# Two of sixteen high halves on VectorE, and z1 scaled four chunks at a time, in a graph network kernel

### What is the reference?

```python
def gcn_layer(adj, x, w):
    return relu(adj @ (x @ w))

h = maximum(layernorm(x), 0)                    # x: 2048 x 256, adj: 2048 x 2048, float32
z = h
for W in (W1, W2, W3, W4, W5, W6):              # 256-128-128-64-128-128-256
    z = gcn_layer(adj, z, W)
x = x + z
h = maximum(layernorm(x), 0)
adj_norm = d[:, None] * (adj + eye) * d[None, :]   # d = rowsum(adj + eye) ** -0.5
return x + relu(adj_norm @ h @ W7)
```

### What does the change do?

VectorE computes scale and high half of blocks 5 and 9, which GpSimd and ScalarE did. GpSimd's next scale (blocks 6 and 10) first waits for VectorE's, as the scales are counted by one semaphore. The last three scalings of z1 are one instruction each instead of four, with the deviations broadcast along the chunk.

```diff
+        HIGH_BY_DVE = (5, 9)
+
+        def act_highs(c):
+            return sum(k not in HIGH_BY_DVE for k in range(c + 1))
...
             def column_scale(c):                       # on GpSimd
 
+                if c - 1 in HIGH_BY_DVE:
+                    pool.wait_ge(a_scale, c)
...
             for c in range(NC - 4):
-                column_scale(c)
+                if c not in HIGH_BY_DVE:
+                    column_scale(c)
...
-                high_halves(c)                         # on ScalarE
+                if c not in HIGH_BY_DVE:
+                    high_halves(c)
...
                 dve.wait_ge(z1_mm, p + 1)              # z1_scaled, on VectorE
+                if p >= 3:
+                    nc.vector.tensor_tensor(z1_h[a // (2 * CG)][:, a % (2 * CG):a % (2 * CG) + CG, :],
+                                            work[:, 3, :].rearrange("p (c n) -> p c n", c=CG),
+                                            rstd[:, a:b].unsqueeze(2).to_broadcast([P, CG, P]),
+                                            ALU.mult).then_inc(z1_ready, 1)
+                    return
...
                 nc.vector.reciprocal(ascale[:, c], ainv[:, c]).then_inc(a_scale, 1)   # column_scale, on VectorE
+                dve.wait_ge(a_scale, c.stop)
...
+            def high_by_dve(c):
+
+                column_scale(c)
+                dve.wait_ge(z1_mm, c // CG + 3)
+                step(nc.vector.tensor_scalar(at_hi[:, c, :], ring[:, c % CG, :], ascale[:, c:c + 1], None, ALU.mult))
+
             def low_halves(c):
 
-                dve.wait_ge(a_hi, c + 1)
+                dve.wait_ge(a_hi, act_highs(c))
...
                     z1_scaled(3)                       # the loop over the blocks, on VectorE
+                if c in HIGH_BY_DVE:
+                    high_by_dve(c)
                 low_halves(c)
```

### Where does the old version spend its time?

One profiled execution on the slowest core, in us unless ns is written; L12 is line 12 of the kernel. 1 busy time (PEld: TensorE's weight loads), 2 busy tenths in 40 slices (PEclk: granted clock), 3 DMA queues, 4 the chain that ended last, 5 costly groups with the idle time before them and its releaser, 6 DMA issues.

```text
span 365.5 us, 4942 instructions
## 1 busy us (share of the span) xinstructions
PE 359.1 (98%) x1864; PEld 178.9 (49%) x1864; DVE 172.1 (47%) x388; ACT 145.0 (40%) x172; POOL 40.6 (11%) x90
## 2 busy tenths in 40 slices
PE   7999999999999999999999999999999999999995
PEld 7554545355444444444544444544554555545552
DVE  2688888699522154454360531156756510500102
ACT  2899898961334565545610000123142120200101
POOL 2435744000000000000003001011101000000000
PEclk9999999999999999999999999999999999999999
DMA  7996757524166546535000000000000010010101
GB/s 239 387 323 256 262 206 248 234 59 152 79 231 230 212 178 234 183 119 224 2 0 0 0 0 3 0 2 0 1 0 2 0 57 2 0 59 0 57 2 57
DMA packets 10931, 39.30 MB, mean 108 GB/s; under 512 B 1056, under 2 KB 6688, under 8 KB 6944
## 3 DMA queue, kind: packets, MB, share of 16 engines
q1 hardware_dynamic: 10912, 39.03, 30.2%
HBM read 36.93 MB, written 2.10 MB: 107 GB/s over the span
## 4 chain that ended last, share of the span: by engine, by line
PE 91%; ACT 3%; DMA 2%; issue 2%; DVE 2%; POOL 0%; POOLq 0%; DVEq 0%; ACTq 0%; SPq 0%
PE acc L1108 19%; PE acc L1110 19%; PE acc L1109 19%; PE acc L1056 10%; PE acc L1134 8%; PE acc L1139 4%; DMA ring<-in_adj_t 2%; PE work L1050 1%; PE work L1023 1%; ACT at_hi L402 1%; ACT at_lo L395 1%; PE acc L1151 1%; PE work L1158 1%; PE work L1159 1%; PE work L1160 1%
## 5 line engine op out<-in xcount | busy, mean ns | idle before, releaser
L1108 PE MATMUL acc<-at_lo,z_hi 128*128 128x512 f16 (+1 forms) x256 | 97.0, 379 | 0.0
L1109 PE MATMUL acc<-at_hi,z_lo 128*128 128x512 f16 (+1 forms) x256 | 97.0, 379 | 0.0
L1110 PE MATMUL acc<-at_hi,z_hi 128*128 128x512 f16 (+1 forms) x256 | 97.0, 379 | 0.0
L626 DVE SCALAR_TENSOR_TENSOR at_lo<-ring,ascale,at_hi 128x2048 f16<-128x2048 f32 x16 | 37.6, 2348 | 8.2 <-ACT at_hi L402 8.0
L1110 PEld LDWEIGHTS acc<-at_hi,z_hi 128*128 128x128 f16 x256 | 25.1, 98 | 30.2
L1108 PEld LDWEIGHTS acc<-at_lo,z_hi 128*128 128x128 f16 x256 | 25.1, 98 | 28.3 <-issue 0.4
L1109 PEld LDWEIGHTS acc<-at_hi,z_lo 128*128 128x128 f16 x256 | 25.1, 98 | 28.0
L402 ACT ACTIVATE at_hi<-ring,ascale 128x2048 f16<-128x2048 f32 x16 | 31.7, 1987 | 0.5 <-POOL ascale L347 0.5
L1134 PE MATMUL acc<-at_hi,z_hi 128*128 128x512 f16 x128 | 31.2, 380 | 0.0
L450 ACT ACTIVATE ring<-ring 128x2048 f32<-128x2048 f32 x16 | 30.4, 1901 | 0.1
L1056 PE MATMUL acc<-ring,z_lo 128*128 128x512 f32 x64 | 29.3, 597 | 0.1
(11 more groups left out here) (227 smaller groups left out, 412.5 us busy)
## 6 DMA issues: line engine op xcount, KB each, us to landing
ring<-in_adj SPq DMA_DIRECT2D x16, 1024.0 KB, 4.9
ring<-in_adj_t SPq DMA_DIRECT2D x15, 1024.0 KB, 4.8
xs<-in_x SPq DMA_DIRECT2D x3, 512.0 KB, 10.8
out<-xs SPq DMA_DIRECT2D x3, 512.0 KB, 2.9
ring<-in_adj_t SPq DMA_DIRECT2D x2, 512.0 KB, 5.9
xs<-in_x SPq DMA_DIRECT2D x2, 256.0 KB, 4.8
tabrow<-tab_rows SPq DMA_DIRECT2D x4, 128.0 KB, 4.7
w7s<-in_L_gnn_W SPq DMA_DIRECT2D x1, 256.0 KB, 4.2
```

The source lines that it names most:

```text
L626: nc.vector.scalar_tensor_tensor(out=at_lo[:, c, :], in0=ring[:, c % CG, :], scalar=ascale[:, c:c + 1], in1=at_hi[:, c, :], op0=ALU.mult, ...
L1108: nc.tensor.matmul(out_, zh, b, start=first, stop=False)
L1109: nc.tensor.matmul(out_, zl, a, start=False, stop=False)
L1110: return nc.tensor.matmul(out_, zh, a, start=False, stop=last)
```

### How fast was the old version?

| what | value |
|---|---|
| time, median of 3 runs | 368.77 us (367.89 to 368.95) |
| the profiled execution's own time | 367.31 us |
| its span in the profile | 365.5 us |
| busy over the span: PE, DVE, ACT, POOL | 98%, 47%, 40%, 11% |
| granted TensorE clock | 1.00 |
| DVE busy in 20:30, 30:40, 40:50, 50:60 us | 7.26, 9.93, 7.94, 9.02 us |
| ACT busy in the same | 9.99, 10.00, 8.62, 9.52 us |
| one high half on ACT (L402), one row sum (L395) | 1.99, 1.90 us |
| one low half on DVE (L626) | 2.35 us |
| one evacuation of 128 x 512 from PSUM on DVE (L652) | 0.69 us |
| one scale of a block on DVE (L609, L610, L612) | 0.14, 0.15, 0.16 us |
| idle time of DVE between its pieces of work, 37 to 60 us | 0.38, 1.63 and 0.84 us |
| chain of waits: DMA ring<-in_adj_t | start 60.37, 7.21 us |
| eight matmul records of a block (L1056), back to back | 3.44 us |

### What was expected?

The prediction took TensorE, fed through four ring slots, to bound the kernel where the change acts. TensorE 2 us later from VectorE's added work, plus some 2 us of handover, summed to 4.2 us: 373.0 us, range 370.0 to 376.5.

### Did it help?

Run time went up by 1.6%.

| | before | after |
|---|---|---|
| time, median of 6 runs each | 368.86 us (367.39 to 369.92) | 374.64 us (373.13 to 376.1) |
| ratio to before, 95% interval | | 1.0158 (1.0129 to 1.0187) |
| span of the profiled execution | 365.5 us | 372.5 us |

The change costs 5.8 us by the medians, and the two traces lie 7.0 us apart. All of that is there by the time TensorE begins the second layer: its first float16 product starts at 82.59 us before and at 89.57 after. From there on both spans last 283 us.

The account below looks back on a forecast made before the run.

Parts of the forecast that it names:

- TensorE bounds the stage: First-stage products on TensorE follow almost without a gap, so a faster ScalarE gives back about 1 us at most.
- VectorE gets 5.4 us of high halves and scale steps: Blocks 5 and 9 on VectorE: 2.2 us per high half plus 0.5 us of scale steps, 5.4 us for both.
- saves 1.3 by scaling z1 in one instruction: Three z1 scalings on VectorE fall from 1.12 to about 0.69 us: 1.3 us back, leaving net 4.1 us added.
- Blocks 9 and 10 about 3 us later, TensorE 2 us later: Net 4.1 us against 2.9 us VectorE idle; chained halves delay blocks 3 us, TensorE 2 us, having 1 us to spare.
- The handover: GpSimd awaits VectorE's scale, then its step takes 2.12 us instead of 0.19; ScalarE's high halves 6, 10 wait some 2 us.
- The path named: TensorE's four ring slots reload only after VectorE's low halves; block 14's reload, ending at 67.63 us, leaves no slack.
- The other side: VectorE's high half at twice the rate, GpSimd not held, wait before block 15 gone: 368.0 us; faster given 0.04.

### Why was the prediction right, and which of its terms were mis-sized?

The forecast was 373.0 us (370.0 to 376.5), slower; measured were 374.64 us, 1.6% above the kernel before.

**The main cause.** Each block needs a scale, then its high half, which ScalarE writes, then its low half, which VectorE writes. The change makes GpSimd wait for VectorE's scale of blocks 5 and 9 before it starts that of blocks 6 and 10. GpSimd's instructions, 0.19 us each when nothing stands in their way, then run beside VectorE's long passes and end only with them: 1.28 and 2.33 us. ScalarE's high halves 6 and 10 stood waiting for 4.46 and 4.70 us, and TensorE, which had waited 0.1 us ahead of these products before, waited 6.2 us. With GpSimd making all scales again, and the two high halves left on VectorE, the kernel took 369.87 us against 369.04, a ratio of 1.0017 (0.9993 to 1.0042). With GpSimd's wait alone taken out, and VectorE still making two scales, it took 370.91 us against 368.55: the wait carries about 3.1 of the 5.8 us (1.7 to 4.5). Most of the rest goes to the scale steps on VectorE: these two kernels differ only in who makes scales 5 and 9, and by 0.57%, about 2.1 us (0.8 to 3.4); their traces lie 1.2 us apart.

**TensorE bounds the stage, so a relieved ScalarE gives back about 1 us at most.** Nothing measured speaks against it. ScalarE's busy time fell by 4.0 us and the kernel did not gain from it in any variant.

**VectorE gets 5.4 us of high halves and scale steps and saves 1.3 by scaling z1 in one instruction, net 4.1.** The first number was too large. A high half was put at 2.2 us, by scaling up four passes over 256 elements each, 1.14 us together. It took 1.29. One short pass is 0.285 us; from there to 2048 elements is 1.0 us for 1792 elements, 0.56 ns each. By this estimate, which takes the two forms of pass as alike, about half of each short pass was a fixed cost, and the scaling counted it eight times. The net is 3.6 - 1.3 = 2.3 us, which is also what VectorE's busy time rose by, from 172.1 to 174.4 us. The Trainium skill, "VectorE: DVE Perf Modes", section "The perf-mode tier table (the rule you actually need)", lists a float32 pass of this kind over 2048 elements in SBUF at 1227 ns, twice the rate of a two-input pass; the trace agrees, with 1.29 us against 2.35 for the two-input low half. The z1 scaling was sized rightly, 0.68 us for a forecast of 0.69. By itself it changed nothing (368.87 us against 369.04), since in the kernel before TensorE never waited for it.

**Blocks 9 and 10 about 3 us later, TensorE 2 us later by this work.** Near, and partly by luck. With VectorE making two scales and two high halves, and GpSimd free of the wait, the kernel took 0.74% more than before, about 2.7 us. In its trace VectorE started low half 4 at 35.51 us, against 34.77 before, and ended low half 10 at 63.20, against 60.29: of the 2.9 us, 0.7 were there ahead of the added work and 2.2 came with it. Two errors of the forecast worked against each other. It put the added work 1.8 us too high, and it took three z1 scalings off the work between blocks 4 and 10, where only one of them, 0.44 us, lies. Counted rightly the work in that stretch is 3.2 us, and about 1 us of it went into VectorE's idle time.

**The handover, GpSimd's wait for VectorE's scale, costs some 2 us more.** The mechanism was right, the size too low: about 3.1 us by the two ratios, though their intervals reach down to 1.7. The forecast counted one held instruction of 2.12 us; in the run two were held for each scale, by the high half and then by the low half. That GpSimd is held, and not merely slow, was shown by letting VectorE wait until the scale of block 6 was there: all five instructions then took 0.19 us. How the 3.1 us divide between the wait itself and the held instructions is open: that kernel took 374.09 us against 369.04, not clearly faster than the changed one; in it VectorE waited 1.43 us at each of the two blocks, the next scale was held instead, and TensorE's clock fell. The Trainium skill, "SBUF — State Buffer", section "SBUF: two separate sides", says that VectorE and GpSimd share a pair of SBUF ports, and that a GpSimd instruction, or a VectorE one in a two-port mode or (against a GpSimd instruction that reads SBUF) with two inputs in SBUF, holds the pair to its end while the other engine blocks. The trace agrees: GpSimd's held instructions ended 0.04 and 0.06 us after VectorE's.

**The path named was that of the ring's slots, which are loaded again only behind the low halves.** Only in part. Of TensorE's 6.2 us of waits, 1.7 were for a load; 4.5 were for the scaling of z1, the products' other operand, which stands right behind low halves 6 and 10 in VectorE's order. The forecast took that scaling for a saving and not for a wait in the making. With GpSimd's wait taken out, these 4.5 us were gone.

**The other side: a high half at twice the rate and GpSimd not held, 368.0 us.** Its first condition nearly came true (1.29 us against the 2.2 of the forecast), its second did not. With all scales on GpSimd, those of blocks 6 and 10 were no longer late, but those of blocks 7 and 11 were held, at a price of 0.62 and 0.69 us for ScalarE. That kernel took 369.87 us, level with before and not under it.

In sum, the forecast added 4.2 us where 5.8 were measured; the term furthest off is that of the handover.

### What carries over to other kernels?

Before a small step is moved to another engine, look at who counts it: a shared semaphore that counts in order makes the engine that was ahead wait for the one that is behind. Then look at what that engine meets when it goes on: here a chain of tiny GpSimd instructions beside VectorE's long passes advanced by one instruction per pass (1.28 and 2.33 us instead of 0.19), so it has to be finished ahead of them, or to fall where nobody waits for it. And size a long pass from a long pass: by the estimate above, about half of a short one was fixed cost.

### What did the hardware show that was not expected?

Part of the time goes with TensorE's clock. Of the six executions of the changed kernel, the three whose mean granted clock was 1.00 took 373.13 to 374.29 us, and the three at 0.995 took 375.00 to 376.10, so the median of 374.64 lies between two groups. Where the clock fell can be seen in the kernel in which VectorE was made to wait for GpSimd's scale: TensorE stood idle for 3.09 us, the clock was at 0.84 in the last two of them and at 0.50, that is 1.2 of 2.4 GHz, in the 6 us behind, though TensorE was busy throughout; eight matmuls took 6.75 us instead of 3.67. In the profiled execution of the changed kernel TensorE stood idle for 2.80 us and its clock stayed at 1.00. So one wait cost 3.1 us more than its length, and another of nearly the same length cost nothing more.
